# Edge products moved to the first layer's loop, source products added by the gather DMA, norm and window sums on TensorE

## The diff under test

1. The edge products (`ea` times `w1a_e`) move to the first edge loop: load, four products, a copy by ScalarE and a store of 512 KB a quad to `edge_a` in DRAM.
2. The second loop loads `edge_a` into an SBUF tile, and the gather of the source products adds onto it (`compute_op=ALU.add`). The tile has eight slots (`FAR`). The index columns come by DMA.
3. The second norm's output is turned by TensorE, so that scale, shift and relu are one ScalarE activation with values per partition, and it is turned back by TensorE.
4. A window is one quad and 64 nodes wide. The sums of the quad before are carried by one product with a shift matrix (`moved`), and plain stores issued by SyncE replace the adding DMA.

```diff
-WINDOW = 2 * QE
+WINDOW = QE
+WIDTH = 64
-PE_ADDS = 2
+FAR = 8
@@ phase_edges0
+        def load_attributes(sp, slot, q):
+            if had(q, RING):
+                sp.wait_ge(a_ready, q - 1)
+            sp.dma_start(ea[:, slot, :], k.ea_T[:, bass.ds(q * QE, QE)]).then_inc(ea_in[slot], 16)
+        def store_products(sp, slot, q):
+            sp.wait_ge(a_kept, q + 1)
+            sp.dma_start(k.edge_a[bass.ds(q, 1)].rearrange("a p m -> (a p) m"), edge_a[:, slot, :]).then_inc(a_stored[slot], 16)
+        def multiply_attributes(pe, slot, q):
+            pe.wait_ge(ea_in[slot], uses(q, slot, 16))
+            if had(q, RING):
+                pe.wait_ge(a_kept, q - 1)
+            for j in range(QT):
+                last = nc.tensor.matmul(ps_a[:, slot, j * H:(j + 1) * H], ea[:, slot, j * P:(j + 1) * P], k.w1a_e[:], start=True, stop=True)
+            last.then_inc(a_ready, 1)
+        def keep_products(act, slot, q):
+            act.wait_ge(a_ready, q + 1)
+            if had(q, RING):
+                act.wait_ge(a_stored[slot], uses(q - RING, slot, 16))
+            nc.scalar.copy(edge_a[:, slot, :], ps_a[:, slot, :]).then_inc(a_kept, 1)
...
                 for slot, at in spans(pe, 0):
                     q = at(0)
+                    multiply_attributes(pe, slot % RING, q)
                     pe.wait_ge(gathered[slot], uses(q, slot, 16 * QT, DEEP))
@@ phase_edges1
-    LOAD, GATHER, A, ADD, GN_A, TURN, B, GN_B, SCALE, SHIFT, EQ, RELU_B, MERGE, SCATTER = 0, 0, 2, 2, 3, 4, 5, 5, 6, 7, 7, 7, 8, 9
+    LOAD, GATHER, SQ_A, GN_A, TURN, B, GN_B, RELU_B, BACK, EQ, MERGE, SCATTER = 0, 1, 4, 5, 6, 7, 8, 9, 10, 10, 11, 12
@@ sync_steps
+                    sp.dma_start(xa_idx[:, slot, :], k.src_quads[bass.ds(q, 1)].rearrange("a p j -> (a p) j")).then_inc(loaded[slot], 16)
+                    if had(q, FAR):
+                        sp.wait_ge(S["norm_a"], q - (FAR - 1))
+                    sp.dma_start(a[:, slot].rearrange("p j h -> p (j h)"), k.edge_a[bass.ds(q, 1)].rearrange("a p m -> (a p) m")).then_inc(loaded[slot], 16)
+                if (q := at(SCATTER)) is not None and windowed:
+                    s = at_slot(slot, SCATTER)
+                    sp.wait_ge(S["out"], q + 1)
+                    sp.sem_inc(k.issued, 1)
+                    if had(q, 1):
+                        sp.wait_ge(added[0], q * 16)
+                    first = sp.value_load(k.base_i[0:1, bass.ds(q, 1)], min_val=0, max_val=N)
+                    sp.dma_start(k.sums1[0][bass.ds(first, WIDTH), :], window_sums[0:WIDTH, s, :]).then_inc(added[0], 16)
@@ gpsimd_steps
-                    nc.gpsimd.tensor_tensor(shifted_b[:, s, :], norm_b[:, s, :], k.g1b_b_all[:].rearrange("p j c -> p (j c)"),
-                                            ALU.add).then_inc(S["shifted"], 1)
...
-                        nc.gpsimd.indirect_dma_start(xa[:, s, j, :], None, k.xa,
-                                                     bass.IndirectOffsetOnAxis(ap=xa_idx[:, s, j:j + 1], axis=0)).then_inc(gathered[s], 16)
+                        nc.gpsimd.indirect_dma_start(a[:, s, j, :], None, k.xa,
+                                                     bass.IndirectOffsetOnAxis(ap=xa_idx[:, s, j:j + 1], axis=0),
+                                                     compute_op=ALU.add).then_inc(gathered[s], 16)
@@ tensor_steps
+                    for j in range(QT):
+                        last = nc.tensor.transpose(psN[:, j, :], norm_b[:, s, j * C:(j + 1) * C], k.eye[:])
...
+                    for j in range(QT):
+                        last = nc.tensor.transpose(psH[:, j, :], hbT[:, s, j * P:(j + 1) * P], k.eye[:])
...
-                    for j in range(PE_ADDS, QT):
-                        last = nc.tensor.matmul(psA[:, s, j, :], ea[:, s, j, :], k.w1a_e[:], start=True, stop=True)
-                    last.then_inc(S["a_edge"], 1)
-                    for j in range(PE_ADDS):
-                        nc.tensor.matmul(psA[:, s, j, :], ea[:, s, j, :], k.w1a_e[:], start=True, stop=False)
-                        last = nc.tensor.matmul(psA[:, s, j, :], k.eye[:], xa[:, s, j, :], start=False, stop=True)
...
                         for j in range(QT):
-                            last = nc.tensor.matmul(psM[:, 0:SW], eq[:, s, j, :], h[:, s, j, :], start=s == 0 and j == 0,
-                                                    stop=s == RING - 1 and j == QT - 1)
+                            last = nc.tensor.matmul(psM[0:WIDTH, s, 0:SW], near[:, s, j, :], h[:, s, j, :], start=j == 0,
+                                                    stop=j == QT - 1 and not carried)
+                        if carried:
+                            pe.wait_ge(S["moved"], q)
+                            pe.wait_ge(S["out"], q)
+                            last = nc.tensor.matmul(psM[0:WIDTH, s, 0:SW], moved[:, s, :], window_sums[:, 1 - s, :], start=False, stop=True)
@@ scalar_steps
+                        nc.scalar.activation(hbT[:, s, :], flat(psN[:]), ACT.Relu, bias=k.gn1b[:, 1:2], scale=k.gn1b[:, 0:1]).then_inc(S["hbT"], 1)
...
+                    nc.scalar.copy(h[:, s, :, 0:C], psH[:]).then_inc(S["h"], 1)
@@ vector_steps
-                    nc.vector.tensor_tensor(norm_b[:, s, :], norm_b[:, s, :], k.g1b_w_all[:].rearrange("p j c -> p (j c)"),
-                                            ALU.mult).then_inc(S["scaled"], 1)
...
-                        nc.vector.tensor_tensor(eq[:, s], k.iota[:, 0:P].unsqueeze(1).broadcast_to((P, QT, P)), spread(k.rel[:, bass.ds(q * QT, QT)], P, P),
-                                                ALU.is_equal).then_inc(S["eq"], 1)
+                        nc.vector.tensor_tensor(near[:, s], k.iota[:, 0:WIDTH].unsqueeze(1).broadcast_to((P, QT, WIDTH)),
+                                                spread(k.rel[:, bass.ds(q * QT, QT)], P, WIDTH), ALU.is_equal).then_inc(S["eq"], 1)
+                        if had(q, 1):
+                            nc.vector.tensor_scalar(moved[:, s, :], k.apart[:], k.step[:, bass.ds(q, 1)], None, ALU.is_equal).then_inc(S["moved"], 1)
...
-                    nc.vector.tensor_tensor(psA[:, s, PE_ADDS:QT], psA[:, s, PE_ADDS:QT], xa[:, s, PE_ADDS:QT], ALU.add).then_inc(S["sum_a"], 1)
```

More of the change, by code:

```diff
@@ L355, in _ @@
             nc.vector.tensor_reduce(least[:], k.rel[:], AX.X, ALU.min).then_inc(extremes, 1)
+            nc.vector.tensor_reduce(back[:], k.step[:], AX.X, ALU.min).then_inc(extremes, 1)
             dve.wait_ge(spread_out, 1)
@@ L419, in phase_weights @@
             (k.b1a_all[:], k.b1a.partition_broadcast(P)), (k.bias0_all[:], k.bias0.partition_broadcast(P)),
-        ] + [(d[:, j, :], s.partition_broadcast(P)) for d, s in ((k.g1b_w_all, k.g1b_w), (k.g1b_b_all, k.g1b_b)) for j in range(QT)] \
-          + [(row[n][:], rows[n][0].unsqueeze(0)) for n in rows]
+            (k.gn1b[:, 0:1], k.g1b_w.unsqueeze(1)), (k.gn1b[:, 1:2], k.g1b_b.unsqueeze(1)),
+        ] + [(row[n][:], rows[n][0].unsqueeze(0)) for n in rows]
         block = ctx.enter_context(nc.Block())
@@ L527, in phase_edges0 @@
         rows_turned, rows_kept = sem("e0_rows_turned"), sem("e0_rows_kept")
-        added, cleared, zero_out, issued = sem("e0_added"), sem("e0_cleared"), sem("e0_zero_out"), sem("e0_issued")
+        added, cleared, zero_out = sem("e0_added"), sem("e0_cleared"), sem("e0_zero_out")
         table_cleared = sem("e0_table_cleared")
+        ea_in = [sem(f"e0_ea_in{i}") for i in range(RING)]
+        a_ready, a_kept = sem("e0_a_ready"), sem("e0_a_kept")
+        a_stored = [sem(f"e0_a_stored{i}") for i in range(RING)]
         block = ctx.enter_context(nc.Block())
@@ L532, in phase_edges0, with products_stored @@
         spans = lambda eng, lag: pipeline(eng, Q, lag, DEEP, DEEP)
-        def sync_steps(sp, windowed):
+        def load_attributes(sp, slot, q):
[17 more added lines that the diff above has]
+            nc.scalar.copy(edge_a[:, slot, :], ps_a[:, slot, :]).then_inc(a_kept, 1)
+        def products_stored(sp):
+            for slot in range(RING):
+                sp.wait_ge(a_stored[slot], 16 * (Q // RING))
+        def sync_steps(sp, windowed):
+            for slot, at in quads(sp, KEEP):
+                if (q := at(0)) is not None:
+                    load_attributes(sp, slot, q)
+                if (q := at(KEEP)) is not None:
+                    store_products(sp, at_slot(slot, KEEP), q)
+            products_stored(sp)
             if windowed:
@@ L637, in tensor_steps @@
                 return
+            for slot, at in quads(pe, 0):
+                multiply_attributes(pe, slot, at(0))
             for step, at in pipeline(pe, Q, MERGE, TURN):
@@ L655, in scalar_steps @@
         def scalar_steps(act, windowed):
+            for slot, at in quads(act, 0):
+                keep_products(act, slot, at(0))
             if windowed:
@@ L857, in phase_edges1 @@
         norm_b = sb("e1_norm_b", [P, RING, QE], FP32)
+        hbT = sb("e1_hbT", [P, RING, QE], FP32)
         h = sb("e1_h", [P, RING, QT, SW], FP32)
```

(128 more changed lines are left out.)

207 lines of the change are left out of this document (80 added, 127 removed).

## What the kernel has to compute

```python
# layer 0: messages of the relation types, summed by source node
x_transformed = jnp.einsum('ni,rio->rno', x, weight)
out = segment_sum(x_transformed[edge_type, dst], src) + bias
x = layernorm(x + out)
# layer 1
se = jnp.concatenate([x[src], edge_attr], axis=1)              # 256 wide
h = relu(group_norm(se @ W1a + b1a, gn1a_w, gn1a_b))           # 256 wide, 8 groups
h = relu(group_norm(h @ W1b + b1b, gn1b_w, gn1b_b))            # 128 wide, 8 groups
agg = segment_sum(h, dst) / maximum(segment_sum(1, dst), 1)
g = relu(group_norm(concatenate([x, agg], 1) @ W2a + b2a, gn2a_w, gn2a_b))
x = layernorm(x + g @ W2b + b2b)
```

## Where the time went without the edit

| | |
|---|---|
| median of 3 runs | 6442.88 us (6431.63 to 6450.8) |
| the profiled execution, own time | 6448.53 us |
| its span | 6447.0 us |
| PE busy | 4627.2 us (72%) |
| VectorE (DVE) busy | 4331.2 us (67%) |
| ScalarE (ACT) busy | 2020.1 us (31%) |
| GpSimd (POOL) busy | 4147.2 us (64%) |
| granted TensorE clock, mean | 0.819 of full |
| DMA | 590.72 MB, mean 92 GB/s |

### Its profile

The page is one execution under the profiler, slowest core; times in us unless marked ns, Lnnn a source line. Parts: engine busy times, 40 slices in busy tenths (PEclk is TensorE's granted clock), DMA queues, the critical chain, the costliest instruction groups (busy, mean ns, idle before and its releaser), DMA issues. The chain is left out here.

```text
span 6447.0 us, 92591 instructions
## 1 busy us (share of the span) xinstructions
PE 4627.2 (72%) x24311; PEld 3898.3 (60%) x24311; DVE 4331.2 (67%) x7379; ACT 2020.1 (31%) x3418; POOL 4147.2 (64%) x3976
## 2 busy tenths in 40 slices
PE   6725445444554555578888888888888888888788
PEld 3324334434444444467777777777777777777655
DVE  8734444444444444668888888888888888888655
ACT  3300000000000000235555555555555555555422
POOL 1047777777777776057777777777777777777500
PEclk8855666666656665689999999999999999999888
DMA  5531111111111112434334433334443443434322
GB/s 187 193 122 50 50 50 50 50 50 50 50 50 50 50 50 52 161 118 105 103 102 105 104 103 104 104 103 104 103 105 102 104 104 102 104 103 105 83 92 91
DMA packets 276362, 590.72 MB, mean 92 GB/s; under 512 B 70612, under 2 KB 112472, under 8 KB 274776
## 3 DMA queue, kind: packets, MB, share of 16 engines
q0 software_dynamic: 163072, 341.12, 20.8%
q1 hardware_dynamic: 111224, 235.94, 11.8%
q10 hardware_dynamic: 2016, 13.08, 0.5%
HBM read 479.54 MB, written 110.31 MB: 91 GB/s over the span
## 5 line engine op out<-in xcount | busy, mean ns | idle before, releaser
L927 POOL DMA_INDIRECT e_xa<-xa_table,e_xa_idx x1664 | 1722.0, 1035 | 1053.4 <-issue 522.3
L560 POOL DMA_INDIRECT e_vals<-y_table,e_y_idx x1664 | 1667.9, 1002 | 570.9 <-issue 441.6
L635 PE MATMUL e_ps_span<-e_picks,e_vals 128*128 128x192 f32 x3328 | 1098.0, 503 | 1148.1 <-DMA e_vals<-y_table,e_y_idx 824.7
L635 PEld LDWEIGHTS e_ps_span<-e_picks,e_vals 128*128 128x128 f32 x3328 | 901.4, 299 | 1344.3 <-DVE acc L604 1254.8
L604 DVE TENSOR_TENSOR acc<-e_ps_span,acc 128x192 f32 x1664 | 595.2, 358 | 1172.1 <-DVE acc L604 616.5
L944 PE MATMUL e_psB<-w1b_c,e_hT 128*128 128x128 f32 x3328 | 726.2, 302 | 0.0
L799 ACT COPY n_sums<-acc 128x896 f32 (+1 forms) x14 | 12.8, 923 | 2257.0 <-PEq L504 2257.0
L1055 DVE TENSOR_REDUCE e_ss_a<-e_sq_a 128x32 f32<-128x1024 f32 x416 | 507.4, 1220 | 288.2 <-ACT e_sq_a L1031 288.2
L945 PE MATMUL e_psB<-w1b_c,e_hT 128*128 128x128 f32 x3328 | 686.6, 290 | 0.0
L1010 ACT ACTIVATE e_hT<-e_psT,gn1a 128x512 f32<-128x512 f32 x832 | 601.7, 773 | 147.0 <-PE e_psT L954 146.9
L944 PEld LDWEIGHTS e_psB<-w1b_c,e_hT 128*128 128x128 f32 x3328 | 538.6, 204 | 100.2 <-issue 100.2
(11 more groups left out here) (179 smaller groups left out, 6812.0 us busy)
## 6 DMA issues: line engine op xcount, KB each, us to landing
e_ea<-in_ea_T SPq DMA_DIRECT2D x416, 256.0 KB
y_table<-t_y SPq DMA_DIRECT2D x98, 512.0 KB, 2.8
e_vals<-y_table,e_y_idx POOLq DMA_INDIRECT x1664, 2.5
e_xa<-xa_table,e_xa_idx POOLq DMA_INDIRECT x1664
sums<-e_window_sums POOLq DMA_DIRECT2D x208, 64.5 KB, 3.4
n_sums<-sums SPq DMA_DIRECT2D x28, 451.5 KB, 4.0
xa_table<-n_xa SPq DMA_DIRECT2D x14, 896.0 KB, 6.5
sums<-zeros ACTq DMA_DIRECT2D x12, 1024.0 KB, 14.4
```

The source lines that it names most:

```text
L560: nc.gpsimd.indirect_dma_start(vals[:, slot, j, :], None, k.y.rearrange("n (r c) -> (n r) c", r=R), bass.IndirectOffsetOnAxis(ap=y_idx[:, ...
L635: last = nc.tensor.matmul(ps_span[:, slot % RING, j, 0:SPAN], vals[:, slot, j, :], picks[:, slot, j, :], start=True, stop=True)
L927: nc.gpsimd.indirect_dma_start(xa[:, s, j, :], None, k.xa, bass.IndirectOffsetOnAxis(ap=xa_idx[:, s, j:j + 1], axis=0)).then_inc(gathered[ ...
```

## Expected

The prediction took DMA to bound the second edge loop at 6.1 us a quad, down from 7.92 bound by TensorE. From 6443 us it took 757 saved and added 83 for the first loop: 5769, so 5770 us, range 5480 to 6150.

## Timing with the edit

Run time went up by 1.4%.

The changed kernel takes 6526.7 us (median of 4 runs, 6520.43 to 6539.7) against 6441.32 us before (4 runs). The ratio is 1.0135, with a 95% interval of 1.0113 to 1.0158. The profiled execution has a span of 6521.8 us, 74.8 us more than before.

The account below looks back on a forecast made before the run.

Parts of the forecast that it names:

- the term for GpSimd: Second edge loop: four gathers of 1.04 us and a gap of 0.3 us each, about 5.2 us a quad.
- the strongest way to slower: Second loop: adding gather at four times the plain price, 8.4 us a quad, 10.3 with the load; kernel near 7500 us.
- 4.2 and 1.9 were assumed: Second loop, DMA engines a quad: adding gather 4.2 us if adding doubles the plain 2.1, load of 0.52 MB 1.9 us.
- The term for TensorE: Second edge loop: TensorE falls from about 6.9 to about 5.4 us a quad.
- VectorE, put at 5.6 with its wait: Second edge loop: VectorE falls to about 5.6 us a quad, its wait on the square root included.
- the 6.1 us of DMA that had been assumed: Second edge loop: adding gather and load on the DMA engines set the new limit, 6.1 us a quad, saving 757 us.
- charged 83 us for the edge products: First loop, 5.24 us a quad before: TensorE takes the edge products, adding 0.2 us a quad, 83 us.
- the clock was higher under the larger load: First loop: TensorE, half busy at a granted clock of 0.62, should get a higher clock from more load.
- the fear of 6.3 us a quad with TensorE at half clock: First loop: a milder miss, TensorE holding it at 6.3 us a quad, taking back some 440 us, still ending faster.

## Afterwards

### Why the prediction was wrong

The prediction was 5770 us (5480 to 6150), and the kernel took 6526.7.

**The main cause.** The added operation made GpSimd's issue of a gather longer, and GpSimd became the engine that paces the second edge loop. The mean issue went from 1.04 us to 1.72 us; four of them with their gaps of 0.30 us are the 8.09 us that a quad takes, where the kernel before took 7.9. Of the 0.68 us, 0.60 us is the addition's own price (0.946 us undisturbed with the addition left out, 1.549 with it). The rest is more stretching by VectorE, 0.17 us a mean issue where the kernel before had 0.08: an issue that begins during the norm's multiply of two SBUF operands ends 1.42 us after that multiply does. With the multiply's factors in PSUM every issue was at most 1.59 us and the kernel took 6247 us, 3.2% less than before the change. So the addition took the large gain, and only with the stretch on top did the kernel become slower than before.

**The step that failed** is the term for GpSimd: "four gathers of 1.04 us and a gap of 0.3 us each, to about 5.2" us a quad (these figures add up to 5.4). It measured 8.09. The term priced an adding gather's issue by the row of a plain one. The addition was priced, but on the DMA engines only, and the strongest way to slower was looked for there as well. The size there was not bad: 3.6 us a quad of all engines for the adding gather and 2.1 for the other queue, where 4.2 and 1.9 were assumed. But this time runs beside the issues, and was not the limit. With half of the bytes the undisturbed issue stayed at 1.548 us, though the adding queue's share of the DMA engines fell from 44.7% to 28.2%; with two gathers of four adding, the two kinds took 1.565 and 0.998 us side by side. Both rule out a load on the DMA engines as what makes the issue long.

The Trainium skill, in "Perfetto Trace Analysis" under "DMA Instruction — SWDGE (GPSIMD)", says that the recorded end of such an instruction is the end of writing the transfer's descriptors and not of the move; half the bytes at an unchanged issue agree with that (1.548 against 1.549 us). "DMA: Bandwidth & Descriptors" in the Trainium skill, under "Anatomy of one DMA — SWDGE (gpsimd) path", lists this writing as "small, variable"; here the issue is not small beside the rest and decides the time, 1.55 us against 0.95.

**What held.** The term for TensorE was right, which shows once the addition is off the gather. With the gather plain and overwriting, so that the edge products are left out, the loop took 5.44 us a quad with TensorE busy all the time (5.4 had been said for it), and the kernel took 5431 us. VectorE, put at 5.6 with its wait, fits in the same 5.44. GpSimd's issues and gaps filled 97% of the same stretch, so it was close to being the limit there too. With the gather plain and VectorE adding, the whole computation took 5771 us. That this is the figure that had been forecast is chance: the loop took 6.25 us a quad with VectorE busy for 91% of it and GpSimd full with stretched issues, and not the 6.1 us of DMA that had been assumed.

**The first loop** was charged 83 us for the edge products and took 13 us more. GpSimd's gathers with their gaps fill 95% of it, as they filled 97% before. TensorE took the products in: its busy time went from 50% to 71% of the window, and its granted clock, a mean over stretches at half and at full clock, from 0.62 to 0.89. So the clock was higher under the larger load, as had been said, and the fear of 6.3 us a quad with TensorE at half clock did not come true: the loop took 5.3 us a quad.

**What stays open** is what GpSimd does in the 0.60 us. The adding queue shows 143 packets a gather where the plain gather shows 48, which would go with more descriptors to write, but no run tests that. How short a VectorE instruction can be and still stretch an issue was not tried; in the kernel before it shows behind the scale, of 0.69 us. Nor was VectorE's addition tried together with the multiply's factors in PSUM.

### What to carry to other kernels

An operation handed to a DMA has two prices, one on the DMA engines and one on the engine that issues it; look for an issue row of the same kind, and where there is none, treat the plain issue as a lower bound. Where GpSimd's issues already fill two thirds of a loop, work that is taken off other engines but lengthens each issue can cost more than it frees: here 1.2 us of VectorE a quad was the cheaper place for the addition (5771 us against 6527). Where GpSimd paces a loop, look at the start of its long issues: if they begin inside a VectorE instruction with both operands in SBUF, moving one operand to PSUM is worth a run.

### What the runs showed of the hardware that was not expected

- An indirect gather that adds onto SBUF takes 1.55 us of GpSimd for 128 rows, whether a row is 1024 or 512 bytes; a plain one takes 0.95.
- A gather whose issue begins while a large VectorE instruction with two SBUF operands runs (0.69 to 1.22 us here) is held, unless it begins within 0.05 us of that instruction's start: the held issues end 0.82 us (plain) or 1.42 us (adding) after that instruction's end. With one of the operands in PSUM the longest issue fell from 2.60 to 1.59 us. The instruction on VectorE kept its length, 1.21 us. The Trainium skill, "SBUF — State Buffer", "Who interferes with whom", says that a VectorE instruction with two SBUF inputs contends with a GpSimd instruction that reads SBUF. The trace agrees if a gather's issue counts as such an instruction, which no run here shows.
- The stretch recurs: the norm waits, through the squares, for the landing of a quad's last gather, and in the changed kernel its multiply met the start of an issue in about three quads of four (72 long issues among 396, four to a quad).
